# Residual row added by VectorE instead of GpSimd in the dense stage of a two-layer feed-forward kernel

## What was changed

GpSimd no longer adds the zero part to the residual row. VectorE's first operation now adds the zero part to the scaled dense_t, and a second one adds the residual row in place. The first waits for the zero part and the free output tile, the second for the first one's own semaphore and for the load of the residual row. The semaphore s_xz, by which ScalarE knows that a tile of zero parts is free, is now raised by VectorE's first operation.

```diff
-            def add_x1(event):
-                f, half, g, n = event
-                pool.wait_ge(s_zt, f + 1)
-                pool.wait_ge(s_x1l[n % 4], 16 * ((f - n % 4) // 4 + 1) if isinstance(f, int) else 4 * f - 4 * (n % 4) + 16)
-                nc.gpsimd.tensor_tensor(x1r[:, n % 4, :], x1r[:, n % 4, :], zt[:, n % 2, :], ALU.add).then_inc(s_xz, 1)
...
-                    event = final(pr, t + 1, first, last)
-                    if event:
-                        add_x1(event)
                     event = final(pr, t - 1, first, last)
                     if event:
                         store_out(event)
...
-                dve.wait_ge(s_xz, f + 1)
+                dve.wait_ge(s_zt, f + 1)
                 wait(dve, s_os[n % 4], (f - n % 4) * 4)
                 nn = NB * half + n
-                v.scalar_tensor_tensor(ob[:, n % 4, :], dt_[:, n, :], dense_sb[:, 0, nn:nn + 1], x1r[:, n % 4, :],
-                                       ALU.mult, ALU.add).then_inc(s_o, 1)
+                v.scalar_tensor_tensor(ob[:, n % 4, :], dt_[:, n, :], dense_sb[:, 0, nn:nn + 1], zt[:, n % 2, :],
+                                       ALU.mult, ALU.add).then_inc(s_xz, 1)
+                dve.wait_ge(s_xz, f + 1)
+                dve.wait_ge(s_x1l[n % 4], 16 * ((f - n % 4) // 4 + 1) if isinstance(f, int) else 4 * f - 4 * (n % 4) + 16)
+                v.tensor_tensor(ob[:, n % 4, :], ob[:, n % 4, :], x1r[:, n % 4, :], ALU.add).then_inc(s_o, 1)
```

## The program it belongs to

```
x = x + L0_ffn(L0_cond(x, A, B, adapter))             # per-head 128 -> 512 -> gelu -> 128
x = x + L1_ffn(L1_cond(x, session, lens, W, W2), ...) # mixer, then a dense layer
...
# L1_ffn, the dense stage:
w = (unpack6(qweight) - zero_point) * scale      # 2048 x 2048, 6-bit integers
out = einsum('bsk,nk->bsn', y, w) + bias         # y: 32 x 128 x 2048
```

## Baseline

| | |
|---|---|
| median of 3 runs | 2051.92 us (2049.39 to 2055.98) |
| profiled execution, its own time | 2054.79 us |
| its span | 2053.1 us |
| mean granted TensorE clock | 0.968 |
| busy over the span: TensorE / VectorE / ScalarE / GpSimd | 91% / 69% / 66% / 46% |
| the addition L718 on GpSimd | x128, 194.2 us, mean 1517 ns |
| the output row L1460 on VectorE | x128, 109.3 us, mean 857 ns |
| idle of VectorE ahead of L1460 | 91.7 us, of it 57.4 us for L718 |
| load of a residual row (x1r), store of an output row | 4.7 us, 4.3 us from issue to landing (median) |

### Its profile

How to read it: one execution, slowest core, us unless ns; L and a number is a source line. 1 busy time by engine, 2 the same in 40 slices (tenths; PEclk the granted TensorE clock), 3 DMA queues, 4 the chain that set the end, 5 groups by cost and what they waited for, 6 DMA issues and landing times. The chain is left out here.

```text
span 2053.1 us, 37803 instructions
## 1 busy us (share of the span) xinstructions
PE 1873.0 (91%) x10784; PEld 1487.8 (72%) x10785; DVE 1421.3 (69%) x1936; ACT 1356.7 (66%) x1835; POOL 952.4 (46%) x941
## 2 busy tenths in 40 slices
PE   3568788999999999999999699999999999999996
PEld 1246666878887788878888578777887788778875
DVE  3445555888888888888888677886387637763677
ACT  1046566888888888888888555646565556556654
POOL 4236644665646654575555176624042404241325
PEclk9679999999999999999999899999999999999998
DMA  7976655755458545574455497658566745775575
GB/s 248 333 221 205 226 175 178 200 162 157 149 159 211 157 132 162 168 199 140 150 158 155 127 313 257 211 183 267 139 189 210 258 140 180 221 247 149 174 240 186
DMA packets 228985, 397.12 MB, mean 193 GB/s; under 512 B 26497, under 2 KB 104705, under 8 KB 226306
## 3 DMA queue, kind: packets, MB, share of 16 engines
q1 hardware_dynamic: 102000, 198.38, 32.6%
q0 software_dynamic: 48384, 152.87, 22.6%
q10 hardware_dynamic: 78482, 44.48, 7.4%
HBM read 285.52 MB, written 110.12 MB: 193 GB/s over the span
## 5 line engine op out<-in xcount | busy, mean ns | idle before, releaser
L942 PE MATMUL psum<-yh,qf 128*128 128x512 f32 x1792 | 708.2, 395 | 37.1 <-DVE yl L1419 13.7
L944 PE MATMUL psum<-yl,qf 128*128 128x512 f32 x1792 | 703.8, 393 | 0.0
L942 PEld LDWEIGHTS psum<-yh,qf 128*128 128x128 f32 x1792 | 340.1, 190 | 121.4 <-issue 24.9
L718 POOL TENSOR_TENSOR x1r<-x1r,zero_part 128x512 f32<-128x512 f32 x128 | 194.2, 1517 | 484.5 <-ACT zero_part L1154 370.5
L944 PEld LDWEIGHTS psum<-yl,qf 128*128 128x128 f32 x1792 | 340.5, 190 | 69.3
L824 PE MATMUL psum<-act_h,dwt 128*128 128x512 f32 x1024 | 345.8, 419 | 3.1 <-DVE act_l L1301 3.1
L1301 DVE TENSOR_TENSOR act_l<-act_raw,act_h 128x1024 fp32r<-128x1024 f32 x256 | 317.6, 1241 | 26.8 <-ACT act_raw L1011 26.8
L1114 ACT ACTIVATE qf<-qi 128x1024 fp32r<-128x1024 int8 x160 | 171.0, 1069 | 169.4 <-PE psum L944 129.7
L1009 ACT ACTIVATE act_h<-psum 128x1024 fp32r<-128x1024 f32 x256 | 265.0, 1035 | 17.6 <-PE psum L803 17.4
L1011 ACT ACTIVATE act_raw<-psum 128x1024 f32<-128x1024 f32 x256 | 266.9, 1043 | 0.0
L601 POOL DMA_INDIRECT x_rows<-xt,step_x_idx x128 | 144.8, 1131 | 242.2 <-DVE xt L1359 220.5
(11 more groups left out here) (108 smaller groups left out, 2954.7 us busy)
## 6 DMA issues: line engine op xcount, KB each, us to landing
y_raw_a<-y_rows SPq DMA_DIRECT2D x288, 256.0 KB, 4.4
xch<-xT SPq DMA_DIRECT2D x64, 512.0 KB, 4.2
x1r<-x_rows SPq DMA_DIRECT2D x128, 256.0 KB, 4.7
out<-out_rows POOLq DMA_DIRECT2D x128, 256.0 KB, 4.3
y_rows<-y_turned ACTq DMA_DIRECT2D x120, 256.0 KB, 2.6
y_raw_b<-y_rows SPq DMA_DIRECT2D x96, 256.0 KB, 4.5
gw<-g_parts SPq DMA_DIRECT2D x48, 256.0 KB, 6.0
g_parts<-gpart ACTq DMA_DIRECT2D x24, 256.0 KB, 5.4
```

Of the source, the lines that this page charges most:

```text
L718: nc.gpsimd.tensor_tensor(x1r[:, n % 4, :], x1r[:, n % 4, :], zt[:, n % 2, :], ALU.add).then_inc(s_xz, 1)
L942: nc.tensor.matmul(psum[:, n, :], qf[:, x % QF, n * P:(n + 1) * P], yh[:, x % 4, :], start=first_mm, stop=False, skip_group_check=True)
L944: mm = nc.tensor.matmul(psum[:, n, :], qf[:, x % QF, n * P:(n + 1) * P], yl[:, x % 4, :], start=False, stop=kk == HK - 1, skip_group_check ...
```

## Measured

New time over old: 0.9889, so faster.

The kernel after takes 2028.64 us (median of 4, 2026.09 to 2037.84), the one before in the same rounds 2053.88 us. The ratio is 0.9889, with a 95% interval from 0.9865 to 0.9913: 25 us faster. The profiled execution has a span of 2026.3 us, against 2053.1 us.

What follows compares the result with a forecast made beforehand. TensorE sets the pace where fed; VectorE, partly late through GpSimd's addition, binds the first pair and pair boundaries. Gains of 4 us (first pair), 3 us (boundaries) and 2 us (end) sum to about 9 us: 2043 us, range 2032 to 2053.

Steps and rivals of the forecast that it cites:

- TensorE sets the pace wherever it is fed: Dense stage: 90 matmuls in 20 us at full rate, 61 from 1320 to 1340 us, 4.94 us wait at a boundary.
- step 4: Other slots: VectorE work of 3.3 us against TensorE's 3.6, so the extra operation stays hidden.
- VectorE's long operations and late starts: Per row: 1.1 to 1.24 us of VectorE time back, 0.75 us for the added operation, about 0.4 us cheaper.
- Ten bound slots of the first pair: First pair: some ten slots bound by VectorE, 4 us less.
- A pair boundary: Three pair boundaries: VectorE's addition starts 1.3 us earlier, the drain follows; 1 us each, 3 us.
- The end: Last rows: two clashes gone against twelve extra operations, partly hidden behind stores in flight; 2 us.
- The strongest case for slower: Bound slots in first pair, boundaries and end: 0.75 us more each, about 21 us, 2073 us; chance of slower 0.11.

Runs made afterwards that it cites:

- reading bystander: Kernel after with a 128x512 GpSimd addition put back at its old place, reading two constant tiles, its result unused and unawaited: 2108.4 us, ratio 1.0278.

## Looking back

### Why the kernel became 25 us faster, and the prediction said 9

**The main cause is that GpSimd's addition and VectorE's operations shut each other out, and the change removes this clash.** With the addition replaced by GpSimd fills that read nothing, and the chain through GpSimd kept, the kernel before fell from 2052.88 to 2027.44 us. That is as much as the whole change gained (2053.88 to 2028.64 us). With an addition that nobody waits for put back beside VectorE, the kernel after rose from 2028.64 to 2108.4 us; with fills there instead it took 2040.75 us, 68 us less.

The clash goes both ways, as timelines of the kernel before show. GpSimd's addition, alone some 1.3 us, is held up by a busy VectorE:

```profile
1324.32 3.30 POOL L718 TENSOR_TENSOR x1r<-x1r,zero_part 128x512 f32<-128x512 f32 x1 [2.26 <-DVE out_rows L1460]
```

It got through only when VectorE fell idle, and VectorE was idle because it waited for this very sum: the addition ended at 1327.62 us and the output row began at 1327.71, after 1.24 idle us. In other slots it is VectorE that is held, for 1.1 us per clash. But a bank drain, whose one input is in PSUM, is not:

```profile
1761.68 1.41 POOL L718 TENSOR_TENSOR x1r<-x1r,zero_part 128x512 f32<-128x512 f32 x1 [2.25 <-DMA x1r<-x_rows]
```

```profile
1761.88 4.86 DVE L1430 TENSOR_TENSOR part<-psum,part 128x512 f32<-128x512 f32 x8
```

Eight drains beside an addition took 4.86 us here, and 4.87 us in the kernel after, which has no addition. The Trainium skill, page "SBUF — State Buffer", section "Who interferes with whom", says that a VectorE instruction with two SBUF inputs contends with a GpSimd instruction that reads SBUF, not with one that only writes, and that one with at most one SBUF input (outside the two-port modes) does not contend. The runs here agree on each of the three: 1.78 us beside an addition, 0.68 us beside fills, 4.86 us for eight drains.

**Steps of the prediction.** The dense stage runs in four pairs of blocks, a pair in seven products (counted from 0) of eight slots, a slot in 16 matmuls. A bank drain empties the PSUM banks after a product, and at a pair boundary TensorE waits for a pair's last drain. The prediction's 9 us were 4 for the first pair, 3 for three pair boundaries and 2 for the end. Placed between drains that both traces have, the two profiled executions differ by 8.6, 11.7 and 2.1 us there, and by 4.7 us in the middle of the later pairs, where the prediction counted nothing.

1. *TensorE sets the pace wherever it is fed, and VectorE is late in the first pair and at pair boundaries.* Right as far as it goes; VectorE was late at one more kind of place (step 4). TensorE's waits for the last drain of a pair, from 1350 us on (us, times, longest), in the kernel before and then in the one after:

```profile
PE psum L942 <- DVE dense_t L1438: 12.4, 3, 5.1
```

```profile
PE psum L932 <- DVE dense_t L1428: 4.7, 2, 3.0
```

2. *VectorE's long operations and late starts come from GpSimd's addition, and a row gains 0.4 us net.* Right in mechanism, near in size. Two slots that follow each other went from 4.40 and 4.17 us to 3.80 us each. Over ten slots of the first pair, from y_sum to y_sum, the kernel before took 42.8 us (1294.56 to 1337.32) and the one after 37.5 us (1294.20 to 1331.65), 0.53 us less per slot.
3. *Ten bound slots of the first pair give 4 us.* Too small: from the drain after product 2 to the one after product 5 the gain was 8.6 us. The ten slots gave 5.3 us. The work around them, from the earlier drain to the first of the ten and from the last of the ten to the drain after product 4, gave 1.6 us more; a y_sum of 1.75 us just before that drain is part of it. The last 1.6 us came behind that drain. Before, TensorE had waited 5.0 us for it, and 11 matmuls behind the wait started 0.43 us apart. After, the wait was 2.2 us and no such stretch followed.
4. *In the later pairs the added operation is hidden, so the middle products count for nothing.* The first half fits; the second is wrong: they gave 1.6, 1.6 and 1.5 us. With four VectorE operations a slot, and 1.1 us for a clash in most of them, VectorE was behind by the time of the drain after product 4, and TensorE made only 83 matmuls in 20 us there (1540 to 1560 us); after, there are 89 and 90 in the two windows around the same drain. The waits of TensorE's weight loads from 1400 to 2010 us before show it, bank by bank; after, this line is gone:

```profile
PEld psum L942 <- DVE part L1430: 8.3, 24, 0.7
```

5. *A pair boundary gives 1 us, because the row before the drain waited 3.23 us for GpSimd's sum at each.* This step failed most: 3.0, 3.9 and 4.9 us, 11.7 in all against 3. The prediction took one boundary for all three. That row waited 2.95 us at the second and 3.23 us at the third, but not at all at the first, and there TensorE still waited 2.35 us for the drain. Clashes had lengthened operations ahead of the row (two took 1.78 us ahead of the third boundary, at 1815.04 and 1818.61, and one 1.77 us ahead of the first, at 1399.92), and the load of the last row's residual is issued only as VectorE gets on with the work for earlier slots. How much each of these gave was not measured by itself. With the clashes gone VectorE's idle time ahead of that row's end was 1.56 us at most, and TensorE's waits at the three boundaries fell from 2.35, 5.12 and 4.94 us to 0, 2.99 and 1.69 us. That is 7.7 of the 11.7 us. Most of the rest is clock: before, each of the three waits was followed by about eight matmuls at half the rate, after, none was. At 1.6 us for each (worked out below) that is an estimate of 4.8 us, a term that the prediction put at nothing.
6. *The end gives 2 us.* Right: 2.1 us from the last pair's drain after product 5 to the end of the span, 1.8 us of it after TensorE's last matmul. The eight last rows take 1.39 us each (2011.77 to 2013.16 for one), with one pause of 0.75 us for a store.
7. *The strongest case for slower, 0.75 us exposed in 28 rows with no clash relieved, 2073 us.* Its condition, that VectorE's lateness has nothing to do with GpSimd's addition, was false. With the second operation left out of the kernel after, it took 2020.96 us: by the medians the operation costs about 7.7 us, and taking GpSimd out of the chain pays about 6.5 us of that back. The intervals behind both differences overlap.

TensorE's clock after a wait, before (timeline), at the third boundary and then at the first:

```profile
1826.90 0.62 PE L942 MATMUL psum<-yh,qf 128*128 128x512 f32 x1 [4.94 <-DVE dense_t L1438]
1827.32 0.63 PE L944 MATMUL psum<-yl,qf 128*128 128x512 f32 x1
1827.75 0.63 PE L942 MATMUL psum<-yh,qf 128*128 128x512 f32 x1
...
1403.61 0.60 PE L942 MATMUL psum<-yh,qf 128*128 128x512 f32 x1 [2.35 <-DVE dense_t L1438]
1404.01 0.63 PE L944 MATMUL psum<-yl,qf 128*128 128x512 f32 x1
1404.43 0.63 PE L942 MATMUL psum<-yh,qf 128*128 128x512 f32 x1
```

The matmuls start 0.43 us apart, the 1.2 GHz level, against 0.227 us at 2.4 GHz. Eight in a row did so after the wait of 4.94 us, 1.6 us lost beside the wait itself, and as many after the wait of 2.35 us, though TensorE had been fed without a pause from 1380 to 1400 us (90 matmuls, granted clock 1.00). After the wait of 2.99 us in the kernel after the second matmul starts 0.33 us behind the first and the others 0.23 us apart, and the window from 1600 to 1620 us has a granted clock of 1.00. The Trainium skill, page "TensorE: Matmul & The Clock Gate", section "Part 1: The HAM clock gate", says that the clock depends on how busy TensorE has lately been, and falls to 1.2 GHz when it idles; the trace agrees for the waits of 4.94 and 2.35 us, and shows one of 2.99 us that did not cost it. So the length of a wait by itself did not decide here whether the clock fell; what did is open.

### What to carry to other kernels

An operation on an idle engine is not free when it reads SBUF on GpSimd beside a VectorE that works on two SBUF inputs: look for VectorE operations that take their usual time plus most of that of GpSimd's (1.78 us against 0.68 us here, beside an addition of 1.3 us), and for GpSimd's that take far longer than alone. Then count the clash at every place where VectorE is late, and with it TensorE's lower clock after a wait, rather than at the one row looked at. The idle time that a profile puts on a dependence can be harmless: with fills in the addition's place it rose from 57.4 to 76.7 us in a kernel that was 25 us faster.

### What the runs showed of the hardware that was not expected

A bystander that reads costs more than the same operation in the chain of waits: 2108.4 us against 2052.88 us in the kernel before. Part of what GpSimd holds falls into VectorE's idle time when VectorE waits for the result; when it does not, more of it hits work. VectorE's operations with two SBUF inputs took 63 us longer in all in the kernel before than the same ones in the kernel after (510.0 against 446.8 us busy from 1175 us on), and 116 us longer with the reading bystander (651.7 against 535.4 us, the second operation of a row included). How the 55 us divide between this, the added VectorE operation and later stores was not measured.

When VectorE's operations follow each other without a gap, an addition of GpSimd that has started can be passed by several of them, as far as the profile's start times for GpSimd can be trusted: the one of 3.30 us above began at 1324.32 us, and four VectorE operations from 1324.25 to 1326.47 us ran at their usual length before it went on.
